# Two-layer attention and routed feed-forward on 8 cores: four key blocks of layer two made after the feed-forward, copies reordered

## The edit

The last four key blocks of layer two (4 to 7) leave the router's stage. Block 4 is made after the last down step, blocks 5 and 6 around the transposes of the normed tokens, block 7 behind the first item's scores. Their copies and subtractions move along on ScalarE and VectorE, into other PSUM banks, and five of the eight matmuls that only kept the clock are gone. Three value copies on ScalarE now stand behind the high parts of the first chunks and between the routed ones; the copy of the transposed weights `cwT` goes from ScalarE to VectorE; more low parts are VectorE's, and other squares are GpSimd's. In the second attention the copy of the attended values goes from VectorE to ScalarE for items 0 to 5.

```diff
--- before.py
+++ after.py
@@ -48,9 +48,10 @@
 CF = CR + CS
 ROUTED_SCALE = 2.5
 RING0S = 4
-F0_LOW_ON_DVE = (3, 5, CF - 2, CF - 1)
-SQ_ON_POOL = (1, 3, 5, CF - 1)
-KEYS_IN_ROUTER = {1: 8, 3: 13, 5: 15}
+F0_LOW_ON_DVE = (0, 1, 2, 4, 6, CF - 2, CF - 1)
+SQ_ON_POOL = (1, 3, CF - 3, CF - 2, CF - 1)
+KEYS_IN_ROUTER = {1: 8, 3: 12}
+KEYS1_BANK = (5, 2, 5, 2, 0, 4, 2, 4)
 LAG0 = 3
 
 E1, D1 = 8, 512
@@ -85,6 +86,11 @@
 
     pair, half, bp = j // 4, j % 4 // 2, j % 2
     return pair, half, bp, PAIR * pair + bp
+
+
+def attended_on_act(L, j):
+
+    return L == 1 and j < ITEMS - 2
 
 
 def second_half(b):
@@ -301,7 +307,7 @@
 
 
         VALUES = ({(2, True): 2, (2, False): 3, (3, True): 4, (3, False): 5, (4, True): 6, (4, False): 7},
-                  {(0, True): 6, (1, False): 7})
+                  {(1, True): 6, (1, False): 7})
 
         def values_bank(L, n):
             if n < (2, 6)[L]:
@@ -471,6 +477,7 @@
                     if L == 1:
 
                         pe.wait_ge(S["v_sb"], (4, 6)[j])
+                        pe.wait_ge(K["kp_lo"], 8 + (5, 7)[j])
                 else:
                     pe.wait_ge(S["sub"], j - 1)
                 ts = slice(b * P, (b + 1) * P)
@@ -580,6 +587,7 @@
                     pe.wait_ge(X[L]["t_sb"], 2 * (k - 1))
                 else:
                     pe.wait_ge(F["x_upd"], NPAIR)
+                    pe.wait_ge(K["kp_lo"], 2 * NCH)
 
             def bank5_filled(L, k):
 
@@ -684,7 +692,7 @@
                     pe.wait_ge(F["cwT_sb"], 1)
                     pe.wait_ge(F["pairs"], 1)
 
-                    pe.wait_ge(K["kp_lo"], 8 + NCH)
+                    pe.wait_ge(K["kp_lo"], 8 + 4)
                 need(pe, F["weighted"], i - CS - 1)
                 c = f0_chunk(i)
                 T.matmul(bank(2 + i % 2, P, TOK), pairs[:, c * P:(c + 1) * P], cwT[:], start=True, stop=True).then_inc(F["bc_psum"], 1)
@@ -718,7 +726,20 @@
                     pe.wait_ge(K["f_lo"], 4 + 4)
                 else:
                     pe.wait_ge(K["kp_lo"], 8 + p - 1)
-                keys(1, p, 2 if p % 2 else 5)
+                keys(1, p, KEYS1_BANK[p])
+
+            def keys_behind(p):
+
+                if p == 4:
+                    pe.wait_ge(X[1]["v_sb"], 4)
+                elif p == 5:
+                    pe.wait_ge(F["yT_sb"], NPAIR)
+                    pe.wait_ge(F["x_upd"], 1)
+                elif p == 6:
+                    pe.wait_ge(X[1]["v_sb"], 6)
+                else:
+                    pe.wait_ge(K["kp_lo"], 8 + 6)
+                keys(1, p, KEYS1_BANK[p])
 
             def f0():
                 f0_tokens_T(0)
@@ -730,10 +751,10 @@
                 f0_logits()
                 for i in range(CF - 1):
                     f0_up(i)
-                    if i < NCH - 1:
+                    if i < 3:
                         keys_ahead(i + 1)
 
-                pe.wait_ge(K["kp_lo"], 8 + NCH)
+                pe.wait_ge(K["kp_lo"], 8 + 3)
                 for n in range(2):
                     values(1, n, values_bank(1, n))
                 pe.wait_ge(F["relu"], CF - 1)
@@ -753,6 +774,7 @@
                         f0_spread(i)
                     if i >= CS + LAG0:
                         f0_down(i - LAG0)
+                keys_behind(4)
                 for pr in range(NPAIR):
                     f0_out(pr)
 
@@ -760,6 +782,7 @@
             def x1_fill(k, ahead):
                 if k == 0 and ahead:
                     tokens_T(1, 1)
+                    keys_behind(7)
                 values_of(1, k, ahead)
                 if k == 1 and not ahead:
 
@@ -1036,9 +1059,11 @@
 
                 pe.wait_ge(F["weighted"], CR)
                 values(1, n, values_bank(1, n))
-            keep_clock(4, 1)
+            keys_behind(5)
+            keep_clock(2, 7)
             tokens_T(1, 0)
-            keep_clock(4, 1)
+            keys_behind(6)
+            keep_clock(1, 7)
             for k in range(ITEMS + 1):
                 slot(1, k, x1_fill)
             f1_start()
@@ -1093,6 +1118,10 @@
                 if 2 <= k < ITEMS + 2 and (L, k) != (0, 2):
                     weights_T(L, k - 2)
                 before_exp(k)
+                if 2 <= k < ITEMS + 2 and attended_on_act(L, k - 2):
+                    act.wait_ge(X[L]["pv_psum"], k - 1)
+                    half, bp = of_item(k - 2)[1:3]
+                    S_.copy(oT[:, half * HALF:(half + 1) * HALF, bp], by_batch(bank(6, P, BANK), HALF)).then_inc(X[L]["oT_sb"], 1)
                 if (L, k) == (0, 1):
                     for n in range(2):
                         values(0, n, values_bank(0, n))
@@ -1173,24 +1202,21 @@
                 f0_sigmoids()
                 for i in range(CF - 1):
                     f0_relu(i)
-                    if i < NCH - 1:
+                    if i < 3:
                         keys_ahead(i + 1)
                     if i not in SQ_ON_POOL:
                         f0_square(i)
-                for n in range(3):
-                    values(1, n, values_bank(1, n))
-                act.wait_ge(F["cwT_psum"], 1)
-                S_.copy(cwT[:], bank(7, LOW + NE, TOK)).then_inc(F["cwT_sb"], 1)
                 act.wait_ge(F["sq"], squares_before(CS)[0])
+                act.wait_ge(F["sq_pool"], squares_before(CS)[1])
                 f0_hi(0)
+                f0_hi(1)
+                values(1, 0, values_bank(1, 0))
                 f0_relu(CF - 1)
-                act.wait_ge(F["sq_pool"], squares_before(CS)[1])
-                f0_hi(1)
                 for i in range(CS, CF):
                     act.wait_ge(F["weighted"], i - CS + 1)
                     f0_hi(i)
-                    if i == CS:
-                        values(1, 3, values_bank(1, 3))
+                    if i - CS < 3:
+                        values(1, i - CS + 1, values_bank(1, i - CS + 1))
                 act.wait_ge(F["down"], CF)
                 for pr in range(NPAIR):
                     ts = slice(pr * PW, (pr + 1) * PW)
@@ -1209,6 +1235,7 @@
             def x1_before(k):
                 if k == 0:
                     tokens_hi(1, 1)
+                    keys(1, 7, KEYS1_BANK[7])
 
                     act.wait_ge(F["x_upd"], NPAIR)
                 if k < ITEMS - 1:
@@ -1359,9 +1386,12 @@
             for k in range(ITEMS + 2):
                 slot(0, k, x0_before, x0_after)
             f0()
+            keys(1, 4, KEYS1_BANK[4])
             for n in (4, 5):
                 values(1, n, values_bank(1, n))
+            keys(1, 5, KEYS1_BANK[5])
             tokens_hi(1, 0)
+            keys(1, 6, KEYS1_BANK[6])
             for k in range(ITEMS + 1):
                 slot(1, k, x1_before, x1_after)
             f1_start()
@@ -1449,7 +1479,7 @@
                         maxima(L, k)
                     below_maxima(L, k)
                 fill(k, True)
-                if 2 <= k < ITEMS + 2:
+                if 2 <= k < ITEMS + 2 and not attended_on_act(L, k - 2):
                     attended(L, k - 2)
                 for b in WO_SLOTS.get(k, ()):
                     updated(L, b)
@@ -1587,11 +1617,12 @@
                 fused_lo(1, 2, 2)
                 f0_tokens_lo(1)
                 fused_lo(1, 3, 3)
-                ahead = iter(range(NCH))
+                ahead = iter(range(4))
 
                 def next_keys():
-                    p = next(ahead)
-                    keys_lo(1, p, 2 if p % 2 else 5)
+                    for p in ahead:
+                        keys_lo(1, p, KEYS1_BANK[p])
+                        break
 
                 def low(i):
                     dve.wait_ge(F["h_hi"], i + 1)
@@ -1599,12 +1630,16 @@
 
                 next_keys()
                 router(next_keys)
+                low(0)
+                dve.wait_ge(F["cwT_psum"], 1)
+                V.tensor_copy(cwT[:], bank(7, LOW + NE, TOK)).then_inc(F["cwT_sb"], 1)
+                low(1)
                 for i in range(CS, CF):
                     dve.wait_ge(F["bc_psum"], i - CS + 1)
                     dve.wait_ge(F["sq"], squares_before(i + 1)[0])
                     dve.wait_ge(F["sq_pool"], squares_before(i + 1)[1])
                     V.tensor_tensor(hidden0(i), hidden0(i), bank(2 + i % 2, P, TOK), ALU.mult).then_inc(F["weighted"], 1)
-                    if f0_low_on_dve(i - 1):
+                    if i > CS and f0_low_on_dve(i - 1):
                         low(i - 1)
                 if f0_low_on_dve(CF - 1):
                     low(CF - 1)
@@ -1717,6 +1752,7 @@
                 if ahead:
                     if k == 0:
                         tokens_lo(1, 1)
+                        keys_lo(1, 7, KEYS1_BANK[7])
                     if k == 7:
                         normalise(3, 0)
                     if k == 8:
@@ -1803,9 +1839,12 @@
             for k in range(ITEMS + 2):
                 slot(0, k, x0_fill)
             f0()
+            keys_lo(1, 4, KEYS1_BANK[4])
             normalise(2, 0)
+            keys_lo(1, 5, KEYS1_BANK[5])
```

(11 more changed lines are left out.)

## The program it belongs to

```python
# x [32,128,128], ctx [32,77,96]; two layers, each: cross-attention, then feed-forward
x = x + xattn(layernorm(x), ctx, L0...)     # 16 heads of 64; softmax(q k^T / 8) v, then Wo, bo
x = x + ffn_routed(layernorm(x), L0...)
x = x + xattn(layernorm(x), ctx, L1...)
x = x + ffn_attn_moe(layernorm(x), L1...)   # one-head self-attention, then 8 softly gated experts
...
def ffn_routed(x2):                          # 16 experts of width 64, and a shared one of 256
    scores = sigmoid(x2 @ gate_w.T)
    # 2 of 4 groups by their two best (scores + bias), then the 4 best experts; weights normed, x 2.5
    routed = sum over experts e: cw[:, e] * (square(relu(x2 @ up_w[e].T)) @ down_w[e].T)
    return routed + square(relu(x2 @ shared_up.T)) @ shared_down.T
```

## Baseline

| | before |
|---|---|
| median of 3 runs | 224.78 us (224.62 to 226.16) |
| profiled execution | 223.96 us, span 222.1 us on the slowest core |
| TensorE matmul busy | 199.6 us (90%) |
| VectorE busy | 164.7 us (74%) |
| ScalarE busy | 129.1 us (58%) |
| GpSimd busy | 84.1 us (38%) |
| granted TensorE clock, mean by core | 0.954 to 0.984 |

### One profiled run, no edit

How to read it: one execution, slowest core, us unless ns; L and a number is a source line. 1 busy time by engine, 2 the same in 40 slices (tenths; PEclk the granted TensorE clock), 3 DMA queues, 4 the chain that set the end, 5 groups by cost and what they waited for, 6 DMA issues and landing times.

```text
span 222.1 us, 3909 instructions; the slowest of 8 cores (219.6 to 222.1 us)
## 1 busy us (share of the span) xinstructions
PE 199.6 (90%) x1385; PEld 165.6 (75%) x1385; DVE 164.7 (74%) x338; ACT 129.1 (58%) x249; POOL 84.1 (38%) x102
## 2 busy tenths in 40 slices
PE   4769999999999999678988889969898999999994
PEld 1559966789888887455566779758797989868884
DVE  0166989777875898419567996865869998999882
ACT  2126775665652689926345754444187689967750
POOL 0030724244231023356147666665111707944110
PEclk9758999999999999979999999988999999999999
DMA  5997650000060000000035212303300000000001
GB/s 96 231 232 161 182 167 0 4 0 4 0 189 3 0 3 0 0 0 1 0 71 156 94 33 64 94 4 94 96 3 0 0 0 3 0 3 0 1 0 47
DMA packets 15289, 11.33 MB, mean 51 GB/s; under 512 B 3541, under 2 KB 13327, under 8 KB 15271
## 3 DMA queue, kind: packets, MB, share of 16 engines
q1 hardware_dynamic: 15271, 11.10, 19.1%
HBM read 10.83 MB, written 0.26 MB: 50 GB/s over the span
## 4 chain that ended last, share of the span: by engine, by line
PE 62%; DVE 17%; ACT 7%; issue 5%; DMA 4%; POOL 3%; SPq 1%; DVEq 0%; ACTq 0%; POOLq 0%
PE banks L74 12%; PE banks L76 11%; PE banks L75 11%; PE banks L543 6%; PE banks L513 5%; PE banks L495 5%; DMA x<-in_x 4%; PE banks L437 3%; DVE x_mx L1411 2%; DVE f_hl L1714 2%; DVE x_prob L1418 2%; POOL f_hl L1875 2%; DVE x_rs L1424 1%; PE banks L605 1%; DVE bn L1383 1%
## 5 line engine op out<-in xcount | busy, mean ns | idle before, releaser
L1846 POOL TENSOR_TENSOR x_prob<-x_prob,x_ri 128x308 f32<-128x308 f32 x32 | 21.9, 705 | 33.9 <-DVE x_ri L1426 33.9
L1714 DVE TENSOR_TENSOR f_hl<-f_h,f_hh 128x512 fp32r<-128x512 f32 x32 | 31.2, 985 | 2.4 <-ACT f_hh L1287 1.8
L1280 ACT ACTIVATE f_h<-banks,f_cols 128x256 f32<-128x256 f32 (+1 forms) x48 | 24.5, 546 | 10.0 <-PE banks L76 9.7
L1839 POOL TENSOR_TENSOR f_w_l<-raw,f_w_h 128x512 fp32r<-128x512 f32 x16 | 21.1, 1324 | 11.9 <-ACT f_w_h L1056 11.9
L74 PE MATMUL banks<-f_hh,f_w_h 128*128 128x256 f32 (+1 forms) x58 | 20.6, 355 | 4.2 <-POOL f_hl L1875 1.7
L1090 ACT COPY x_pT<-banks 77x512 f32<-77x512 f32 x32 | 17.1, 583 | 7.5 <-PE banks L495 7.4
L74 PE MATMUL banks<-xh,f_w_h 128*128 128x256 f32 (+1 forms) x58 | 19.8, 342 | 0.3 <-issue 0.3
L495 PE MATMUL banks<-ident,x_prob 128*77 128x128 f32 x128 | 18.5, 286 | 1.4 <-POOL x_prob L1846 1.1
L75 PE MATMUL banks<-f_hl,f_w_h 128*128 128x256 f32 (+1 forms) x58 | 19.5, 337 | 0.0
L76 PE MATMUL banks<-f_hh,f_w_l 128*128 128x256 f32 (+1 forms) x58 | 19.4, 335 | 0.0
L75 PE MATMUL banks<-xl,f_w_h 128*128 128x256 f32 (+1 forms) x58 | 19.3, 333 | 0.0
(11 more groups left out here) (241 smaller groups left out, 514.6 us busy)
## 6 DMA issues: line engine op xcount, KB each, us to landing
raw<-in_L_ffn_W SPq DMA_DIRECT2D x8, 512.0 KB, 3.8
wo<-in_L_xattn_Wo SPq DMA_DIRECT2D x2, 512.0 KB, 8.1
raw<-in_L_xattn_Wk SPq DMA_DIRECT2D x2, 384.0 KB, 6.7
raw<-in_L_xattn_Wv SPq DMA_DIRECT2D x2, 384.0 KB, 7.5
raw<-in_L_xattn_Wq SPq DMA_DIRECT2D x2, 256.0 KB, 8.0
f_h<-in_L_ffn_up_w SPq DMA_DIRECT2D x1, 512.0 KB, 7.9
f_h<-in_L_ffn_down_w SPq DMA_DIRECT2D x1, 512.0 KB, 5.7
raw<-in_L_xattn_Wq SPq DMA_DIRECT2D x1, 512.0 KB, 7.4
```

The source lines that it names most:

```text
L1280: last = S_.activation(h1[:, s % RING1, hs], bank(s % 2, P, hs.stop - hs.start, hs.start), ACT.Relu, bias=cols[:, c:c + 1])
L1714: V.tensor_tensor(hl1[:, b], h1[:, b], hh1[:, b].bitcast(F32), ALU.subtract).then_inc(M["h_lo"], 1)
L1839: G.tensor_tensor(lo[0:rows, ws], raw[0:rows, s, piece * BANK:(piece + 1) * BANK], hi[0:rows, ws].bitcast(F32), ALU.subtract).then_inc(RAW ...
L1846: G.tensor_tensor(prob[:, j % 3, hs], prob[:, j % 3, hs], ri[:, j % 2, hs].unsqueeze(2).broadcast_to([P, HALF, NK]), ALU.mult).then_inc(X[ ...
```

## On the chip

The edit saved 3.3% of the run time.

| | before | after |
|---|---|---|
| median | 225.25 us (224.62 to 226.16, 4 runs) | 217.76 us (217.53 to 218.04, 4 runs) |
| ratio, 95% interval | 1 | 0.9665 (0.9624 to 0.9707) |
| profiled execution, its span | 223.96 us, 222.1 us | 217.56 us, 215.7 us |
| VectorE, ScalarE, GpSimd busy | 164.7, 129.1, 84.1 us | 164.5, 131.4, 81.9 us |

The kernel became 7.5 us faster (6.6 to 8.5 us by the interval). Single executions in which the cores of one die ran longer at a lower granted clock, or which took over 1.5% more than the fastest of the same kernel, are left out of every median, range and ratio here. The engines are busy about as long as before (TensorE 197.4 instead of 199.6 us, ScalarE 2.3 us more, GpSimd 2.2 us less): what went away is waiting.

A forecast was written before the change was run, and what follows sets the result against it. Bound by waits between router and feed-forward end, not one engine. Terms -7 + 2.2 + 0.4 - 0.6 = -5.0 us, shaded to -4.4: 220.4 us, range 216.8 to 223.6.

The forecast's parts named there:

- the attended copies: Second attention: six copies of 0.60 us move from VectorE to ScalarE, in slots VectorE's only at first; 0.6 us less.
- shading of 0.6 us: Whole kernel: the summed gain of 5.0 us cut to 4.4, since not all of an advance usually survives.
- The router's stage: Router: without four key-block subtractions of 0.80 us and some 0.6 us of waits, it should end near 86.2 us, not 90.0.
- The down stretch: Router's end to last down step: down steps end near 100 us against 107.6; 7.6 us less, counted as 7.
- the first product: Feed-forward start on VectorE: low parts at 0.69 us and value copies out of the way let it start near 88.6 us.
- three squares in a row on GpSimd: Feed-forward: GpSimd's squares now follow one another, so the gain of 7.6 us is counted as 7.
- the clock of 0.63: TensorE after the second down step's wait, before the change: granted clock 0.63 for four microseconds; no separate gain claimed.
- The time given back: Feed-forward to second attention: four moved subtractions cost 2.2 us, about 1 us more hidden; key matmuls cost 0.4 us.
- the matmuls ahead of the output transposes: Between feed-forward and second attention: key matmuls placed before those transposes cost 0.4 us.
- What the moved blocks net: Router's 3.8 us earlier end less 2.6 us returned before the second attention: 1.2 us by the prediction's terms.
- The counter-case: Second attention: ScalarE holds exponentials, 3.2 us of subtractions exposed, clock drop of 2 us; 225.8 us; slower given 0.07.

## Afterwards

### Why the prediction was right, and where it was not

The prediction was 220.4 us (216.8 to 223.6), from a sum of -7 us up to the last down step, +2.6 us given back by the moved key blocks, -0.6 us for the attended copies, and a shading of 0.6 us. Measured were 217.76 us, a ratio of 0.9665 (0.9624 to 0.9707): inside the range, and the gain of 7.5 us is 3.1 us more than the 4.4 forecast.

**The main cause.** About 4.9 us of the gain come from the new order of the copies and the new sharing of low parts and squares between VectorE and GpSimd, not from the moved key blocks. With only these put back as they were, the kernel took 223.09 us instead of 217.76; with only the key blocks put back it took 219.50. Before, the first high parts (`f_hh`) stood on ScalarE behind three value copies and the copy of the router's transposed weights, and the first low parts stood on GpSimd (1.28 us each) with a square (L1881) between them. The kernel before:

```profile
90.03 1.53 ACT L1080 COPY v<-banks 77x512 f32<-77x512 f32 x3
...
91.45 0.59 ACT L1183 CAST f_cwT<-banks 80x512 fp32r<-80x512 f32 x1
91.93 0.64 ACT L1161 CAST f_hh<-f_h 128x512 fp32r<-128x512 f32 x1
...
93.94 1.04 POOL L1881 TENSOR_TENSOR x_oT<-x_oT 128x512 f32<-128x512 f32 x1
...
94.13 0.47 PE L74 MATMUL banks<-f_hh,f_w_h 128*128 128x512 f32 x1 [1.30 <-ACT f_hh L1161]
```

TensorE waited 1.30 us before the first down step and 1.28 us before the second, its granted clock fell from 1.00 to 0.50, the 1.2 GHz level, and the down steps dragged. The stretch from the router's end to the copy of the down sums, median over the cores, was 18.19 us before and is 13.95 after. With the value copies alone put ahead of the first high parts again it took 15.78 us; with the old sharing alone it took 16.02 us, and the router 0.75 us more.

**The router's stage: right.** The prediction said the router would end 3.8 us earlier, from four subtractions of 0.80 us and their waits. Its interval fell from 13.69 to 9.99 us, 3.7 us, and with the key blocks put back it was 13.73 us. It needed one thing that the prediction did not name. With the key blocks moved and the old sharing the router's interval was 10.74 us, since then a square runs on GpSimd beside a router step with two inputs in SBUF, which took 0.97 us beside it (GpSimd 1.04 us) and 0.23 us without. In the kernel before, that square ran beside a key block's subtraction, which took its usual 0.80 us, so that it cost nothing. The Trainium skill, "SBUF — State Buffer", section "Who interferes with whom", says that a VectorE instruction with two SBUF inputs contends with a GpSimd instruction that reads SBUF, and calls the pair of ports that the two engines share an exclusive lock; the trace agrees, with 0.97 against 0.23 us.

**The down stretch: mechanism right, gain set too low, and two steps missed that offset each other.** It forecast the last down step near 100 us against 107.6, and it came at 100.1. (The 107.6 is from a core whose clock fell for 3.4 us; on the six with 6.8 us the stretch before was some 0.6 us longer.) But the first product, forecast at 88.6 us, started at 89.36: the first low part took 1.17 us instead of 0.69 beside a GpSimd square, and the copy of the transposed weights waited for TensorE's transposes until 88.08 us. From the first product to the end of the down steps it took 10.7 us, not 11.3. Then the prediction cut 7.6 to 7 us for three squares in a row on GpSimd. They cost nothing that shows at the end of the stretch: the gain up to the copy of the down sums, median over the cores, was 3.7 + 4.24 = 7.9 us, 0.9 us more than the 7.

**Where the clock stood in it.** The prediction named the clock of 0.63 but gave it no term. Idle matmuls in TensorE's two waits of the old kernel held the clock at 1.00 and shortened the stretch by 1.15 us, the whole by 1.2 us (ratio 0.9948, 0.9912 to 0.9983), with the second down step as late as before. So the fall was a consequence worth 1.15 of 4.24 us; the order and sharing of the copies was the cause of both.

**The time given back: direction right, too high.** It forecast 2.2 us for the four subtractions and 0.4 us for the matmuls ahead of the output transposes, 2.6 in all. Measured were 1.71 us: 0.17 before the sum onto x, 0.64 up to the layer norm, 0.20 up to the first maxima, 0.70 between the first two maxima. So more of the subtractions' time was hidden than the 1 us assumed.

**What the moved blocks net: right by luck.** The prediction's terms give 3.8 - 2.6 = 1.2 us for them, and 1.2 us it is, but neither of the two ways there was as forecast. They take 3.7 us from the router in the changed kernel and give back 1.7 us behind the down steps, which would leave 2.0 us. With the blocks in the router's stage the down stretch was 13.09 us, without them 13.95 us: 0.86 us of the router's lead is not passed on, which the prediction did not see. TensorE's transposes of the router's weights begin 1.26 us behind the router's end instead of 0.39 us (medians), as its up and value matmuls ahead of them, which follow ScalarE's rectified chunks, end later against the router. The kernel with the blocks in the router's stage, to set beside the rows at 85.98 and 87.44 us of the changed one:

```profile
90.77 0.23 DVE L1600 TENSOR_TENSOR x_oT<-f_cw,x_oT 128x64 fp32r<-128x64 f32 x1
...
91.38 0.60 PE L686 MATMUL banks<-ident,x_oT 128*80 128x128 f32 x4
```

**The attended copies: right size by luck, wrong place.** It forecast 0.6 us in the first slots of the second attention, where the chain runs over VectorE. The intervals between the maxima did not change by 0.01 us (26.13 us from the second to the last item). The 0.6 us came behind them: one copy no longer stands ahead of the last item's sums. With the copies put back on VectorE the part behind the last maxima was 76.18 instead of 75.56 us.

**The counter-case did not come.** It had ScalarE hold the exponentials back for six slots, all subtractions exposed and the clock falling again, for 225.8 us; its terms, -7 + 3.6 + 3.2 + 2, would in fact come to 226.6. ScalarE did not hold the exponentials back, since the items kept their pace. With fewer warming matmuls the clock did not fall between the feed-forward and the last items on any core; that the moved key matmuls fill the same waits is likely, but was not tried. The shading of 0.6 us for advances that do not survive was not needed: the sum of the intervals is -3.7 - 4.24 + 1.71 - 0.6 = -6.8 us, inside the 6.6 to 8.5 us measured. The 0.7 us between it and the medians' 7.5 us are not accounted for.

### What to carry to other kernels

When a stage is handed over (a weight becomes ready and a pipeline starts on it), look at what each in-order engine has standing ahead of the first item of the pipeline: here three copies needed only later, and low parts on the slower engine with a square between them, were worth 4.9 us, and 3.2 us of subtractions taken out of the stage ahead netted 1.2. Moving work off a critical engine nets only what does not reappear: subtract what comes back where it lands, and check whether a second engine was just as late at the hand-over. When work moves away from an engine, look at what its neighbours then run beside: a VectorE step of 0.23 us took 0.97 us beside a GpSimd square that had cost nothing while another subtraction stood there.

### What the runs showed of the hardware

- One VectorE step with two SBUF inputs took 0.97 us beside a GpSimd operation of 1.04 us and 0.23 us alone. A low part took 1.17 us, a GpSimd square 1.49 us, where they overlapped in the changed kernel, against 0.69 and 1.04 us.
- Before the change TensorE's granted clock fell to 0.50 at 97 us on the profiled core, after two waits of 1.30 and 1.28 us; idle matmuls in them kept it at 1.00 on all eight cores. The fall lasted 3.4 us on two cores and 6.8 us on six, and cost 1.15 us there (median). It also fell on some cores and not on others behind the second attention, before and after the change alike, and cost 1.5 us or more (75.6 against 77.1 us for the rest of the kernel).
